# Two convolution chains and a batched matrix inverse on one core: VectorE and GpSimd orders dealt anew, a shorter inverse square root, one sum moved to VectorE

**Trace summary.** One profiled execution on the slowest core, in us unless ns is written; L12 is line 12 of the kernel. 1 busy time (PEld: TensorE's weight loads), 2 busy tenths in 40 slices (PEclk: granted clock), 3 DMA queues, 4 the chain that ended last, 5 costly groups with the idle time before them and its releaser, 6 DMA issues.

```text
span 713.8 us, 12749 instructions
## 1 busy us (share of the span) xinstructions
PE 605.0 (85%) x3880; PEld 509.4 (71%) x3880; DVE 538.2 (75%) x1550; ACT 342.6 (48%) x681; POOL 242.5 (34%) x315
## 2 busy tenths in 40 slices
PE   0685687799889999999989998999999998977656
PEld 0455686598769787789769886879768876966444
DVE  3765877869978897979887897889797777396560
ACT  0344522574457446555358336645555545622332
POOL 5020622162513550193216351265016231550202
PEclk9998898999999999999999999999999999987888
DMA  5250044055144424344314424442423332300432
GB/s 152 60 157 20 1 121 140 0 125 165 52 129 106 142 75 132 87 114 144 110 54 118 146 79 114 108 139 84 126 71 86 119 101 71 81 31 30 128 93 59
DMA packets 85859, 69.07 MB, mean 97 GB/s; under 512 B 7886, under 2 KB 77166, under 8 KB 84910
## 3 DMA queue, kind: packets, MB, share of 16 engines
q1 hardware_dynamic: 82366, 63.98, 31.5%
q0 software_dynamic: 3456, 4.63, 2.5%
HBM read 31.84 MB, written 25.30 MB: 80 GB/s over the span
## 4 chain that ended last, share of the span: by engine, by line
PE 30%; issue 29%; DVE 17%; POOL 12%; DMA 4%; ACT 3%; SPq 3%; POOLq 0%; DVEq 0%; ACTq 0%
PE conv_ps L624 19%; PE V_ps L754 6%; PE R_ps L754 4%; POOL RX L1186 3%; POOL RC L1181 2%; POOL U L1174 2%; POOL d_C L656 2%; DMA x<-x_dram 1%; POOL RC L1190 1%; DVE st L562 1%; DVE d_A L512 1%; SPq L272 1%; DVE d_C L512 1%; POOL win_A L272 1%; DVE sums L953 1%
## 5 line engine op out<-in xcount | busy, mean ns | idle before, releaser
L624 PE MATMUL conv_ps<-d_C,w_C 128*96 128x512 f32 (+1 forms) x486 | 116.8, 391 | 24.0 <-POOL d_C L656 15.8
L624 PEld LDWEIGHTS conv_ps<-d_C,w_C 128*96 128x96 f32 x486 | 74.8, 166 | 55.0 <-issue 13.9
L1181 POOL TENSOR_TENSOR RC<-RY 128x512 f32<-128x512 f32 x32 | 41.7, 1323 | 208.1 <-ACT RY L858 208.1
L624 PE MATMUL conv_ps<-d_A,w_D 128*96 128x512 f32 (+1 forms) x432 | 103.0, 388 | 4.4 <-DVE w_D L505 3.9
L656 POOL TENSOR_TENSOR d_C<-d_C,ones_all 128x8 fp32r<-128x8 f32 (+1 forms) x96 | 25.9, 307 | 195.9 <-DVE d_C L512 195.9
L624 PE MATMUL conv_ps<-d_A,w_A 128*96 128x512 f32 (+1 forms) x378 | 88.2, 388 | 4.0 <-DVE d_A L512 4.0
L624 PEld LDWEIGHTS conv_ps<-d_A,w_D 128*96 128x96 f32 x432 | 66.2, 165 | 28.3 <-DVE w_D L505 4.0
L624 PEld LDWEIGHTS conv_ps<-d_A,w_A 128*96 128x96 f32 x378 | 59.1, 166 | 25.9 <-DVE w_A L505 4.0
L645 ACT ACTIVATE out_D<-conv_ps,col_D 96x508 f32<-96x508 f32 (+1 forms) x48 | 31.0, 646 | 89.9 <-PE conv_ps L624 89.5
L1011 DVE TENSOR_TENSOR VT<-V_ps,V 128x512 f32<-128x512 f32 x64 | 42.7, 683 | 39.9 <-PE V_ps L754 39.7
L858 ACT ACTIVATE RY<-R_ps 128x512 f32<-128x512 f32 x64 | 37.8, 590 | 56.0 <-PE R_ps L754 55.9
(11 more groups left out here) (189 smaller groups left out, 1215.5 us busy)
## 6 DMA issues: line engine op xcount, KB each, us to landing
win_C<-rows_dram SPq DMA_DIRECT2D x40, 256.0 KB, 4.0
x<-x_dram SPq DMA_DIRECT2D x16, 512.0 KB, 4.3
rows_dram<-x SPq DMA_DIRECT2D x32, 256.0 KB
y<-out_D SPq DMA_DIRECT2D x160, 48.0 KB
win_D<-out_C SPq DMA_DIRECT2D x7, 1056.0 KB, 6.8
x_dram<-out_A SPq DMA_DIRECT2D x35, 192.0 KB, 2.1
win_A<-x SPq DMA_DIRECT2D x84, 64.0 KB
win_A<-x POOLq DMA_DIRECT2D x56, 64.0 KB, 2.7
```

The lines of the kernel that those rows point to most:

```text
L624: ins = pe.matmul(conv_ps[g % 2][0:OP, 0:kn, :], c.w[:, wp, dx * OP:(dx + 1) * OP], c.d[:, dp, k0:k0 + kn, dx:dx + W], start=n == 0, stop= ...
L1181: pool.tensor_tensor(RC[s][:, :, :], RY[s][:, :, :], RY2[s][:, :, :], ALU.add).then_inc(s_half, 1)
```

**Timings so far.**

| what | before |
|---|---|
| time, median of 3 runs | 718.91 us (718.31 to 720.0) |
| the profiled execution: its time / its span | 715.86 us / 713.8 us |
| busy in the whole span: TensorE, VectorE, ScalarE, GpSimd | 605.0, 538.2, 342.6, 242.5 us |
| one cycle of the loop, 334.5 to 412.6 us (78.1 us): TensorE, VectorE, ScalarE, GpSimd busy | 73.24, 65.75, 42.53, 29.83 us |
| granted TensorE clock in that cycle | 1.00 |
| 44 to 102 us (prologue's end and cycle 0, 58 us): TensorE and VectorE busy, clock | 39.95, 36.85 us, 0.88 |
| 650 to 714 us (64 us): TensorE and VectorE busy, clock | 43.66, 26.94 us, 0.85 |

**Task.**

```python
x = x + conv3x3(_gn(x), L0_weights) + biases          # zero padding          (conv A)
x = x + newton_schulz_inverse(_gn(x), 5)              # 16 matrices of 128x128 per image
x = x + circular_conv3x3(_gn(x), L2_weight)           # the fft form          (conv C)
x = x + conv3x3(_gn(x), L3_K), last row and column 0  # zero padding          (conv D)

def newton_schulz_inverse(W, num_iters):
    scale = max_column_abs_sum(W) * max_row_abs_sum(W)
    X = W.T / scale
    for _ in range(num_iters):
        X = X @ (2 * eye - W @ X)
    return X
```

**Modification.**

- The inverse square root for a normalization: five VectorE operations (`newton`) become three (`half_rsqrt`), which give half of it. The constant 1.0 of the tap mask becomes 2.0, so that the stationary matrices carry the factor 2. For conv C the scalar of a partition is picked out before the square root, no longer after it.
- RX = Z + Z2 is made by VectorE straight from PSUM and Z (`dve_z_z2`), no longer by GpSimd. GpSimd makes RC before the two U of a round.
- The stationary matrices of conv C and conv D (`stationary`, ten operations) are made ahead of cycle 0, no longer inside it.
- In `dve_cycle`, `act_cycle` and `pe_cycle` the statistics and high and low parts of conv A, conv C and conv D, and the row statistics B and C stand in other places. The square root for C is taken within conv D. `dve_rows_B_end` moves into the norms of the next cycle.
- ScalarE's high parts of conv C wait for the windows group by group (the first two groups have semaphores of their own).

```diff
     tap = np.zeros((128, TAPS, OUT_ROWS), np.float32)
     for dy in range(TAPS):
         for r in range(OUT_ROWS):
-            tap[(row == r + dy), dy, r] = 1.0
+            tap[(row == r + dy), dy, r] = 2.0
...
 
-        def newton(dve, link, inv, ve, sd, t1, t2):
-
-            link(dve.reciprocal(t1, sd))
-            link(dve.tensor_tensor(t2, t1, t1, ALU.mult))
-            link(dve.tensor_tensor(t2, t2, ve, ALU.mult))
-            link(dve.tensor_scalar(t2, t2, -0.5, 1.5, ALU.mult, ALU.add))
-            link(dve.tensor_tensor(inv, t1, t2, ALU.mult))
+        def half_rsqrt(dve, link, inv, ve, sd, t):
+
+            link(dve.reciprocal(t, sd))
+            link(dve.scalar_tensor_tensor(t, ve, t, sd, ALU.mult, ALU.add))
+            link(dve.reciprocal(inv, t))
...
@@ -710,7 +712,7 @@
 
             s = ch % 2
             if ch >= 2:
-                pe.wait_ge(s_R, at(per_R, b, n_R(0, POWERS - 1, s)))
+                pe.wait_ge(s_E, at(NCHK, b, ch - 1))
             for m in range(NMAT):
                 ins = pe.matmul(R_ps[s][:, m, :], DN[:, NMAT * ch + m, :], DN[:, NMAT * ch + m, :],
                                 start=True, stop=True)
...
@@ -785,8 +783,13 @@
         def pe_cycle(pe, i, prev, nxt, nxt2):
             pe_norms(pe, i, prev, nxt)
             pe_square(pe, i, 0)
-            for k in range(1, POWERS):
-                pe_power(pe, i, 0, k)
+            if prev and nxt:
+                win_mean(pe, cA, i + 1)
+            pe_power(pe, i, 0, 1)
+            pe_power(pe, i, 0, 2)
+            if prev and nxt:
+                win_var(pe, cA, i + 1)
+            pe_power(pe, i, 0, 3)
             for j in range(1, APPLIED):
                 pe_apply(pe, i, 0, j)
                 if j < 3:
@@ -794,34 +797,37 @@
             for g in range(NG):
                 if prev and nxt:
                     conv_group(pe, cA, i + 1, g, (cC, i - 1))
-                if prev and nxt and g == 2:
+                if prev and nxt and g == 3:
                     win_mean(pe, cD, i - 1)
                 if prev and nxt and g == 4:
                     win_var(pe, cD, i - 1)
             beside = (cA, i + 1) if nxt else (cC, i - 1)
             pe_square(pe, i, 1)
-            for k in range(1, POWERS):
-                pe_power(pe, i, 1, k)
-                if not nxt and k == 1:
-                    win_mean(pe, cD, i - 1)
-                if not nxt and k == 3:
-                    win_var(pe, cD, i - 1)
-            filler = 1 if nxt else 2
-            for j in range(1, APPLIED):
-                pe_apply(pe, i, 1, j)
-                if prev and j == filler:
-                    conv_group(pe, cD, i - 1, 0, beside)
-            if nxt:
-                row_mean(pe, st, sB_bn, sB_sum, i + 1)
-            for g in range(1, NG):
+            if not nxt:
+                win_mean(pe, cD, i - 1)
+            pe_power(pe, i, 1, 1)
+            pe_power(pe, i, 1, 2)
+            if not nxt:
+                win_var(pe, cD, i - 1)
+            pe_power(pe, i, 1, 3)
+            pe_apply(pe, i, 1, 1)
+            if prev and nxt:
+                conv_group(pe, cD, i - 1, 0, beside)
+            pe_apply(pe, i, 1, 2)
+            pe_apply(pe, i, 1, 3)
+            for g in range(1 if nxt else 0, NG):
                 if prev:
                     conv_group(pe, cD, i - 1, g, beside)
-                if nxt and g == 1:
-                    row_var(pe, sB_bn, sB_sum, i + 1)
-                if g == 2:
+                if nxt and g == 2:
+                    row_mean(pe, st, sB_bn, sB_sum, i + 1)
+                if nxt and g == 2 and not prev:
+                    row_var(pe, st, dev, sB_bn, sB_sum, i + 1)
+                if g == (3 if nxt else 2):
                     row_mean(pe, st_C, sC_bn, sC_sum, i)
-                if g == 3:
-                    row_var(pe, sC_bn, sC_sum, i)
+                if nxt and g == 4 and prev:
+                    row_var(pe, st, dev, sB_bn, sB_sum, i + 1)
+                if g == (4 if nxt else 3):
+                    row_var(pe, st_C, dev_C, sC_bn, sC_sum, i)
 
         def pe_end(pe):
             i = B - 1
...
@@ -893,40 +898,46 @@
                 act_step(act, i, 0, k, 1)
                 if k == 0:
                     act_U(act, i, 1)
-            if nxt and prev:
-                for g in range(3, NG):
+                if prev and nxt and k == 2:
+                    win_sqrt(act, cA, i + 1)
+            if prev and nxt:
+                for g in range(NG):
                     high_parts(act, cA, i + 1, g)
             keep_x1(act, i)
             act_U(act, i, 2)
             act_U(act, i, 3)
-            for g in range(NG):
-                if nxt and prev:
+            if prev and nxt:
+                for g in range(NG):
                     conv_out(act, cA, i + 1, g)
-                if nxt and prev and g >= 3:
-                    high_parts(act, cD, i - 1, g - 3)
-                if nxt and prev and g == 4:
-                    win_sqrt(act, cD, i - 1)
+                    if g == 4:
+                        high_parts(act, cD, i - 1, 0)
+                    if g == 5:
+                        high_parts(act, cD, i - 1, 1)
+                        win_sqrt(act, cD, i - 1)
             for k in range(POWERS):
                 act_step(act, i, 1, k, 0)
                 act_step(act, i, 1, k, 1)
-                if k == 3 and not nxt:
+                if k == 2 and not nxt:
                     win_sqrt(act, cD, i - 1)
-            for g in range(NG):
-                if prev and not (nxt and g < 3):
+            if prev:
+                for g in range(2 if nxt else 0, NG):
                     high_parts(act, cD, i - 1, g)
             for g in range(NG):
                 if prev:
                     conv_out(act, cD, i - 1, g)
-                if nxt and g == 1:
+                if nxt and g == 2:
                     act_DN(act, i + 1, 0)
                     act_DN(act, i + 1, 1)
-                if nxt and g == 2:
+                if nxt and g == 3:
                     act_DN(act, i + 1, 2)
                     act_DN(act, i + 1, 3)
+                if nxt and g == 4:
                     act_sqrt(act, sB_ve, sB_sd, tB[:, 3, :], tB[:, 2, :], i + 1)
-            act_sqrt(act, sC_ve, sC_sd, tC[:, 3, :], tC[:, 2, :], i)
-            high_parts(act, cC, i, 0)
-            high_parts(act, cC, i, 1)
+                if g == (4 if nxt else 3):
+                    act_sqrt(act, sC_ve, sC_sd, col(cC, SD), col(cC, VE), i)
+            if prev:
+                high_parts(act, cC, i, 0)
+                high_parts(act, cC, i, 1)
...
             dve.wait_ge(s_nT, at(1, b, 1))
             link(dve.tensor_reduce(top[:, :], row_ps[0:2 * C, 128:256], AX.X, ALU.max))
             dve.tensor_scalar(diag[:, :], ident[0:2 * C, 0:2 * C], top[:, :], None, ALU.mult)\
                 .then_inc(s_dg, 1)
-            if nxt and prev:
-                win_stats_2(dve, cA, b + 1)
+            if prev:
+                low_parts(dve, cC, b - 1, 4)
+                low_parts(dve, cC, b - 1, 5)
+                dve_rows_B_end(dve, link, b)
             dve.wait_ge(s_nB, at(1, b, 1))
             link(dve.tensor_copy(norms[:, :], row_ps[:, 256:256 + C]))
             link(dve.tensor_tensor(scl[:, 0, :], norms[:, :], row_ps[:, 256 + C:256 + 2 * C], ALU.mult))
             link(dve.reciprocal(scl[:, 1, :], scl[:, 0, :]))
             dve_R0(dve, b, 0)
-            link(dve.tensor_tensor(scl[:, 2, :].rearrange("p (g a) -> p g a", a=GC),
-                                   scl[:, 1, :].rearrange("p (g a) -> p g a", a=GC),
-                                   tB[:, 4, :].unsqueeze(2).broadcast_to([128, G, GC]), ALU.mult))
+            if not prev:
+                dve_R0(dve, b, 1)
+                dve_rows_B_end(dve, link, b)
+            link(dve.scalar_tensor_tensor(scl[:, 2, :].rearrange("p (g a) -> p g a", a=GC),
+                                          scl[:, 1, :].rearrange("p (g a) -> p g a", a=GC), 0.5,
+                                          tB[:, 4, :].unsqueeze(2).broadcast_to([128, G, GC]),
+                                          ALU.mult, ALU.mult))
             dve.tensor_scalar(scl[:, 3, :], scl[:, 2, :], -1.0, None, ALU.mult).then_inc(s_sc, 1)
-            dve_R0(dve, b, 1)
+            if prev:
+                dve_R0(dve, b, 1)
+            assert link.n == perB, link.n
 
         def dve_R0(dve, b, ch):
 
...
+            row_stats_2(dve, link, st_C, dev_C, sC_bn, sC_sum, tC, b)
             link(dve.tensor_tensor(pick[:, 0, :], tC[:, 0, :], onehot, ALU.mult))
             link(dve.tensor_reduce(col(cC, MEAN), pick[:, 0, :], AX.X, ALU.add))
             dve.tensor_scalar(col(cC, NEG), col(cC, MEAN), -1.0, None, ALU.mult).then_inc(cC.s_fix, 1)
             link(dve.tensor_copy(col(cC, OUTB), col(cC, MEAN)))
 
+        def dve_rows_C_var(dve, link, b):
+
+            dve.wait_ge(sC_sum, at(2, b, 2))
```

(166 more changed lines are left out.)

79 lines of the change are left out of this document (37 added, 42 removed).

**Effect.** The edit saved 6.2% of the run time.

| | before | after |
|---|---|---|
| time, median | 719.33 us (4 runs, 718.31 to 720.0) | 674.59 us (4 runs, 673.51 to 675.11) |
| ratio after / before, 95% interval | | 0.9377 (0.936 to 0.9395) |
| profiled execution: time / span | 715.86 / 713.8 us | 673.51 / 671.5 us |
| TensorE, VectorE, ScalarE, GpSimd busy in the span | 605.0, 538.2, 342.6, 242.5 us | 595.3, 534.4, 342.4, 188.1 us |

What follows compares the result with a forecast made beforehand. The prediction took TensorE to bound the loop, with only its idle time to win. From 718.9 us it subtracted 9 for the loop, 4 for the start with cycle 0 and 1 for the end: 705 us, range 695 to 717.

Steps and rivals of the forecast that it cites:

- The bound and the waits: Loop: TensorE bounds it, busy 73.24 of 78.1 us; no matmul goes, only its 4.9 us idle a cycle can be won.
- 1.5 us a cycle, of 6 cycles 9 us: Loop: the expected gain from TensorE's waits for pads, low parts of conv C, VT and RX, 9 us in all.
- some 1.5 us of small operations saved: Loop, VectorE: this saving set against 2.7 us a cycle for four added sums, leaving it at about 67 of 76 us.
- The start: Before the loop: early stationary matrices end TensorE's 6.93 us standstill but push statistics some 7 us later; net gain 4 us.
- perhaps 1 us: Last cycle and tail: a gain of perhaps 1 us, as their chain of convolution D stays.
- The strongest way to the other side, 726 us: Loop: VectorE's 14 us run delays the second R0, TensorE loses some 2 us a cycle net; slower by over 0.2%: chance 0.10.

**Why the prediction was right in its direction and wrong in its size.**

The kernel went from 719.3 to 674.6 us, where 705 were forecast. The main cause is that TensorE, which bounds the kernel, waits less for VectorE and for what GpSimd makes behind VectorE: of the 42.3 us by which the profiled execution became shorter, 32.6 are idle time of TensorE. In the loop it stood idle 4.9 of 78.0 us per cycle and stands idle 2.0 of 74.0 now; its busy time fell by the other 1.1 us, for which no run shows the reason. Cycles 1 to 6 together became 20.8 us shorter, the start and cycle 0 13.9 us, the last cycle and the tail 7.6 us. Six parts, put without the rest of the change into the kernel before, brought it to 683.7 us together: Z + Z2 on VectorE, the short roots, the stationary matrices early, the square root of C early, the end of rows B moved, one low part of conv D later.

- *The bound and the waits were right.* The forecast said that TensorE's matmuls stay and its named waits (1.7 us for the pads of conv C, 0.8 for its low parts, 1.6 for VT, 0.6 for RX) can be won. All four went.
- *The step that failed first: "1.5 us a cycle, of 6 cycles 9 us".* Cycles 1 to 6 gave 20.8 us. The named waits sum to 4.7 us, and the forecast gave a third of them without a row for the discount. The loop gained 4.0 us per cycle: 2.7 us between the transposes and the norms' sums (12.98 to 10.31 us), 2.1 us in and behind round 1, less about 1 us in round 0. There a new wait of 1.7 us came: ScalarE's square root for conv A now stands ahead of its copies of Z2 and waits 2.28 us for VectorE's statistics, which stand where GpSimd adds.
- *The short roots were sized as work and not as a chain.* The forecast booked "some 1.5 us of small operations saved" against VectorE's busy time (alone in the kernel before they saved 2.2 us of it a cycle). These operations depend on each other and stand right ahead of weights and low parts that TensorE waits for. Given back alone in the kernel after, they cost 10.8 us (674.6 to 685.4), and put alone into the kernel before they gained 11 us (717.2 to 705.9): the largest single part by the medians, in the loop 1.4 us a cycle against 1.1 for Z + Z2. In the whole kernel the stationary matrices' 9.8 us are within the noise of it.
- *The start was misjudged in sign.* The forecast had the stationary matrices push the row statistics 7 us later, which fits the 12.2 us that the ten operations took in cycle 0, less a wait of 4.9. Ahead of cycle 0, with GpSimd not adding, each takes 0.46 us; all ten fit into the wait for x1, and the statistics begin at 48.7 us as before (48.9). The start gained 4.8 us; by the two timelines that is the variance's matmul, 2.3 us earlier behind half a group of conv A instead of a group and a half, and the end of rows B, which left its path: from the last transposes to the norms' sums it took 5.84 us in place of 8.61, and 5.48 with that move alone. Making the stationary matrices early was worth 9.8 us alone, all of it in cycle 0.
- *The last stretch, "perhaps 1 us", gave 7.6.* The last cycle's orders alone gained 7.8 us by the medians, of which its trace shows 3.9 in that stretch. Putting only conv D's statistics back in one block cost nothing that the runs resolve (674.0 us). Which of the orders carries it stays open, and so does the clock's part: the granted clock of that stretch was 0.86 before and 0.90 after.
- *The strongest way to the other side, 726 us, did not come.* It had low parts of A, statistics of D and both R0 in one run of VectorE delay the second R0 behind conv A. They do stand there, but the second R0 is ready at 382.4 us and TensorE uses it at 383.6, and no wait shows.
- *Contention with GpSimd was missing from the sum.* With only Z + Z2 given back to GpSimd the kernel took 680.3 us (a loop of 75.4 us); with the RC sums left out of the computation it took 661.1 (72.1 us); with two useless sums more per round 680.7 (74.8 us). VectorE's low parts of conv A and D took 0.92 and 0.88 us on average in a cycle before, and 0.70 after; with only Z + Z2 moved to VectorE in the kernel before, its busy time rose by at most 1.0 us a cycle (65.7 to 66.7) for four sums of 0.68 us. But after the change three other operations stand beside GpSimd's sums at 1.24 to 1.31 us each, so the contention moved rather than went.

**What to carry to other kernels.**

A short chain of dependent operations ahead of what the bounding engine waits for is first priced at its full length times the number of cycles, however much slack its engine has on average: nine operations of 0.2 us cost 1.8 us a cycle in one kernel and 1.4 in the other. Six operations that were only moved into another wait gave 0.3. Where the bounding engine's waits are few and named, count each in full for a change that takes all their causes, and less for a single move: the square root of C and the low part of D alone each won 0.8 us of a wait of 1.6 to 1.7. Take an operation's duration from the place to which it goes, not from where it stood: the same 128x288 operation took 0.46 us in one place and 1.4 us in another. Keep small VectorE operations on SBUF away from the times when GpSimd adds: moving one block of them by one place cost 26 us. And where an engine's queue holds a small operation that waits for another engine, everything behind it waits too: ScalarE's square root held up a copy that TensorE needed, for 1.7 us a cycle.

**What the runs showed of the hardware.**

VectorE operations on SBUF slow down while GpSimd runs a sum of 128x512 (1.27 us each). Slowed were operations with two tensors from SBUF (0.46 to 1.4 us for 128x288; 0.74 to 1.83 for a low part of 128x512; 0.16 to 1.18 for two elements per partition) and operations with one tensor and scalars (128x128 from 0.35 to 1.31 us). Not slowed were operations that read PSUM (VT 0.68 to 0.69 us everywhere), statistics (0.55 us) and reciprocals (0.16 us). A slowed small operation takes about as long as one GpSimd instruction, with one element per partition (1.24 us) as with 128 (1.31 us), and GpSimd loses little: its sums take 1.27 us beside them and up to 1.5 us beside larger ones. The Trainium skill says in its page "GPSIMD Engine Reference", section "Key points", that GpSimd shares its SBUF interfaces with VectorE, with contention for VectorE instructions in a 2-port mode or with two SBUF inputs. The trace agrees for the operations with two SBUF inputs, at 1.18 us for two elements per partition in place of 0.16; whether the slowed ones with a single tensor ran in such a mode, no run here shows.
